# Int8 weight chunks regrouped in the first stage of a two-layer attention and feed-forward kernel, and one unrounding step moved from VectorE to ScalarE

**Profile.** How to read it: one execution, slowest core, us unless ns; L and a number is a source line. 1 busy time by engine, 2 the same in 40 slices (tenths; PEclk the granted TensorE clock), 3 DMA queues, 4 the chain that set the end, 5 groups by cost and what they waited for, 6 DMA issues and landing times.

```text
span 262.7 us, 4425 instructions
## 1 busy us (share of the span) xinstructions
PE 215.2 (82%) x1461; PEld 166.4 (63%) x1461; DVE 194.5 (74%) x442; ACT 180.2 (69%) x361; POOL 148.3 (56%) x264
## 2 busy tenths in 40 slices
PE   7694969887986799777778889899999999787574
PEld 7473858775864354223456778697979788676352
DVE  3686896977799679997776776969697977763541
ACT  1464548566873869796446878899998686965703
POOL 3252363553452149980423579696969697959450
PEclk9889877997999889997999999999999999999865
DMA  5996001101000000001001010111110102011011
GB/s 138 309 372 223 17 24 39 43 2 41 2 0 0 1 2 0 0 2 40 0 0 40 2 41 0 44 41 42 40 40 25 58 2 81 0 42 40 0 42 40
DMA packets 11897, 12.34 MB, mean 47 GB/s; under 512 B 1122, under 2 KB 11364, under 8 KB 11876
## 3 DMA queue, kind: packets, MB, share of 16 engines
q1 hardware_dynamic: 11152, 11.54, 13.1%
q10 hardware_dynamic: 724, 0.53, 1.1%
HBM read 7.87 MB, written 2.10 MB: 38 GB/s over the span
## 4 chain that ended last, share of the span: by engine, by line
DVE 31%; POOL 23%; PE 19%; ACT 12%; SPq 5%; issue 4%; DMA 4%; POOLq 0%; DVEq 0%
DVE h_max L880 7%; POOL z_all L496 4%; POOL z_all L497 4%; DMA ctx_all<-in_ctx 4%; POOL z_all L503 3%; POOL z_all L504 3%; SPq L330 3%; POOL x_all L459 3%; PE psum L1051 3%; DVE entries L908 2%; PE psum L1173 2%; PE psum L1243 2%; DVE kn_all L711 2%; ACT z_all L559 2%; DVE a L983 2%
## 5 line engine op out<-in xcount | busy, mean ns | idle before, releaser
L1051 PE MATMUL psum<-diag_bonus,entries 128*128 128x128 f32 x128 | 27.4, 319 | 4.8 <-ACT v_all L542 3.5
L1051 PEld LDWEIGHTS psum<-diag_bonus,entries 128*128 128x128 f32 x128 | 23.5, 229 | 6.8 <-ACT v_all L542 5.3
L597 ACT ACTIVATE hid<-psum,vecs,s1x 128x1024 f32<-128x1024 f32 (+1 forms) x17 | 18.8, 1151 | 3.8 <-PE psum L1127 3.6
L382 POOL TENSOR_TENSOR x_veps<-x_mv,ln_eps 128x2 f32<-128x2 f32 x16 | 8.2, 512 | 22.2 <-DVE x_mv L706 21.6
L459 POOL TENSOR_TENSOR x_all<-parts,x_all 128x256 f32<-128x256 f32 x16 | 11.8, 754 | 15.7 <-DVE parts L914 15.4
L1052 PE MATMUL psum<-cst,states 128*128 128x128 f32 x64 | 19.8, 310 | 0.0
L614 ACT ACTIVATE hid<-hid,round_bias,scale_col 128x1024 f32<-128x1024 f32 x15 | 17.6, 1234 | 2.3 <-DVE scale_col L835 2.3
L1076 PE MATMUL psum<-w1T 128*128 128x512 bf16 x63 | 16.8, 414 | 2.4 <-DVE parts L798 2.2
L625 ACT ACTIVATE psum<-psum,neg_max 128x256 f32<-128x256 f32 x32 | 14.2, 445 | 6.5 <-DVE neg_max L931 6.4
L880 DVE TENSOR_REDUCE h_max<-hid 128x1 f32<-128x1024 f32 (+1 forms) x17 | 18.3, 1150 | 0.0
L1243 PE MATMUL psum<-cst,z_all 128*128 128x128 f32 x128 | 17.1, 288 | 1.4 <-POOL z_all L504 1.4
(11 more groups left out here) (183 smaller groups left out, 658.4 us busy)
## 6 DMA issues: line engine op xcount, KB each, us to landing
ctx_all<-in_ctx SPq DMA_DIRECT2D x16, 128.0 KB, 2.4
hid<-in_L_ffn_w SPq DMA_DIRECT2D x2, 1024.0 KB, 10.7
ctx_all<-v_all SPq DMA_DIRECT2D x16, 128.0 KB, 2.0
out<-x_all SPq DMA_DIRECT2D x16, 128.0 KB, 1.7
x_all<-in_x SPq DMA_DIRECT2D x3, 512.0 KB, 11.2
x_all<-in_x SPq DMA_DIRECT2D x2, 256.0 KB, 5.3
raw_tern<-in_up_t SPq DMA_DIRECT2D x1, 512.0 KB, 9.1
raw_tern<-in_down_t SPq DMA_DIRECT2D x1, 512.0 KB, 10.2
```

Of the source, the lines that this page charges most:

```text
L597: nc.scalar.activation(hid[:, dst:dst + n], psum[:, src:src + n], ACT.Gelu, bias=b1_col[:, c:c + 1], scale=s1x[:, c:c + 1]).then_inc(gelu_ ...
L1051: mm(out, entry[:, 1:SPAN], diag_bonus[:, c, :], start=True, stop=False)
```

**Starting point.**

| what | value |
|---|---|
| time, median of 3 runs | 261.87 us (261.8 to 264.77) |
| time of the profiled execution | 264.71 us |
| its span | 262.7 us |
| mean granted clock of TensorE | 0.931 of full |
| busy share: PE, DVE, ACT, POOL | 82%, 74%, 69%, 56% |
| first stage, second stage, third stage (read from the timeline) | 0 to 88 us, 88 to 122 us, 122 to 262.7 us |

**Computes.**

```python
x = x + _wkv(w, u, _layernorm(x), ctx)            # L0_xattn: decayed softmax scan over the tokens, per feature
x = x + _dyn_quant_ffn(_layernorm(x), w1, b1, w2, b2)     # L0_ffn
x = x + _softmax_attention(_layernorm(x), ctx, Q, K, V)   # L1_xattn
x = x + _ternary_hadamard_ffn(_layernorm(x), w_up, w_down)  # L1_ffn

def _dyn_quant_linear(x, w, b):
    qx, sx = _quant_per_tensor(x)      # one int8 scale from max(abs(x)) of the whole tensor
    qw, sw = _quant_per_channel(w)     # one int8 scale per row of w
    return (qx @ qw.T) * (sx * sw) + b

def weight_quant(w):                   # ternary weights of L1_ffn
    scale = clip(mean(abs(w)), 1e-5)   # one scale per tensor
    return clip(round(w / scale), -1, 1) * scale
```

**Change tried.**

- `w1_chunks`: before, pair p had chunk p - 1 (pairs 1 to 6) and the last pair had two; now pairs 3 to 6 have two each, and the others none. Four buffers of rounded rows in place of two.
- `w1_scales` (VectorE) moves from the middle of step 1 to the end of step 2, behind `a_mix`.
- The statistics of x for sequences 8 to 15 are taken in two groups, at steps 2 and 3, in place of one at step 2; GpSimd has one group of four small operations more.
- `w2_scales` moves from the last `a_max` into step 8, and the sums of the ternary weights no longer wait for it on ScalarE.
- `diag_s2` is made by GpSimd in one operation, in place of two on VectorE in the second stage.
- The two halves of `qzT[1]` are unrounded by ScalarE after the gelus of chunks 2 and 3, in place of VectorE ahead of the first maximum.
- Two matmuls in place of four that only keep the clock, behind the first per-tensor scale; the spreading of the w2 scales (`b_spread`, `b_ternary`) moves from chunk 4 to chunk 5.

```diff
-X_GROUPS = (0, 2), (2, 4), (4, 8), (8, 16)
-B_SPREAD, B_W2 = 4, range(6, 10)
+X_GROUPS = (0, 2), (2, 4), (4, 8), (8, 12), (12, 16)
+B_SPREAD, B_W2 = 5, range(6, 10)
+W1_FIRST = 3
...
         def w1_chunks(p):
 
-            return list(enumerate(range(max(p - 1, 0), OC1 if p == PAIRS - 1 else p)))
+            return [(j, 2 * (p - W1_FIRST) + j) for j in range(2)] if W1_FIRST <= p < W1_FIRST + OC1 // 2 else []
...
-            stage_a(pool, (1, a_begin), (2, a_x2), (2, a_x2_rstd), (at_step(1), lambda: x_group(2)), (at_step(2), lambda: x_group(3)))
+            stage_a(pool, (1, a_begin), (2, a_x2), (2, a_x2_rstd), (at_step(1), lambda: x_group(2)), (at_step(2), lambda: x_group(3)),
+                    (at_step(3), lambda: x_group(4)))
+            pool.wait_ge(s2_ready, 1)
+            nc.gpsimd.tensor_tensor(diag_s2[:, :].rearrange("p (c o) -> p c o", c=KC), ident.unsqueeze(1).to_broadcast([P, KC, P]),
+                                    s12[:, OC1:OC1 + KC].unsqueeze(2).to_broadcast([P, KC, P]), ALU.mult).then_inc(diag_s2_ready, 1)
...
-                    act.wait_ge(w1_turned, max(o - 1, 0))
-                    nc.scalar.activation(w1_rows[o % 2], raw_w1[:, o * DIM:(o + 1) * DIM], ACT.Identity, bias=round_bias[:, :],
+                    act.wait_ge(w1_turned, max(o - 3, 0))
+                    nc.scalar.activation(w1_rows[o % 4], raw_w1[:, o * DIM:(o + 1) * DIM], ACT.Identity, bias=round_bias[:, :],
...
-            act.wait_ge(s2_ready, 1)
             act.wait_ge(tern_in, 32)
             for i in range(2):
                 nc.scalar.activation(tern_abs_out[:, i * HID1:(i + 1) * HID1], raw_tern[:, i * HID1:(i + 1) * HID1], ACT.Abs,
                                      accum_out=tern_sum[:, i:i + 1]).then_inc(tern_abs, 1)
+            act.wait_ge(s2_ready, 1)
...
+                    if r == 0 and c in (2, 3):
+                        half = c - 2
+                        act.wait_ge(qz_turned, 2 + half + 1)
+                        nc.scalar.activation(qzT[1][:, :, half * BANK:(half + 1) * BANK],
+                                             bank16(4 + 2 * half, KC * 2 * BANK, 0, KC).rearrange("p (c t) -> p c t", c=KC)[:, :, 0:BANK],
+                                             ACT.Identity, bias=unround_bias[:, :], scale=LOW_SCALE).then_inc(qzT_ready, 1)
...
             def a_max(h, p):
                 if p == PAIRS - 1:
-                    w2_scales()
...
-                    (2, a_x2_stats), (0, a_den), (at_step(2), lambda: x_group(3)), (at_step(1), w1_scales), (at_step(PAIRS), lambda: w2_absmax(1)),
-                    (1, a_parts), (1, a_mix))
+                    (2, a_x2_stats), (0, a_den), (at_step(2), lambda: x_group(3)), (at_step(3), lambda: x_group(4)), (at_step(PAIRS), lambda: w2_absmax(1)),
+                    (at_step(PAIRS), w2_scales), (1, a_parts), (1, a_mix), (at_step(2), w1_scales))
...
             b_round(1, 1)
-            w2_diagonal()
-            b_turned(1, 0)
-            b_turned(1, 1)
...
-            keep_clock(4, 1, w1T[:, 0, 0:P], w1T[:, 0, 0:BANK])
+            keep_clock(2, 1, w1T[:, 0, 0:P], w1T[:, 0, 0:BANK])
```

More of the change, by code:

```diff
@@ L138, in build @@
         raw_w1, raw_w2 = unused(0, OC1 * DIM), unused(OC1 * DIM, KC * HID1)
-        w1_rows = [unused(OC1 * DIM + KC * HID1 + h * DIM, DIM) for h in range(2)]
-        tern_abs_out = unused(OC1 * DIM + KC * HID1 + 2 * DIM, 2 * HID1)
+        w1_rows = [unused(OC1 * DIM + KC * HID1 + h * DIM, DIM) for h in range(4)]
+        tern_abs_out = unused(OC1 * DIM + KC * HID1 + 4 * DIM, 2 * HID1)
         raw_tern = sb("raw_tern", [P, 2 * HID1])
@@ L763, in w2_scales @@
                 nc.vector.reciprocal(s12i[:, part], s12[:, part]).then_inc(s2_ready, 1)
[L765 to L768, removed]
             def a_entries(h, p):
@@ L1069, in w1_turn @@
                     for c in range(KC):
-                        last = tr(bank16(4 * h + 2, P, j * DIM + c * P), low(w1_rows[o % 2][:, c * P:(c + 1) * P]), ident16[:, :])
+                        last = tr(bank16(4 * h + 2, P, j * DIM + c * P), low(w1_rows[o % 4][:, c * P:(c + 1) * P]), ident16[:, :])
                     last.then_inc(w1_turned, 1)
```

**Predicted.** It saw no engine full in the first stage, VectorE bounding step 2, and ScalarE becoming the second stage's limit. About +3 us in the first stage and -2.5 in the second gave 262.4 us, 80% range 259.0 to 265.5.

**After the run.** Change in run time: +2.2%.

The changed kernel takes 268.15 us (median of four runs, 266.73 to 269.47) against 262.03 us: a ratio of 1.022, 95% interval 1.0176 to 1.0264, so 4.6 to 6.9 us slower. Its profiled execution took 269.47 us, span 267.4 us. Each ratio here is to the kernel before as timed alongside (its medians ran from 262.03 to 263.57 us) and leaves out the slow runs, those over 1.5% above the fastest of their kernel.

The account below looks back on a forecast made before the run.

Parts of the forecast that it names:

- +3 us in the first stage: First stage: later maximum, extra w1 copies and roundings outweigh the split statistics; sum about +3 us.
- "2.6 us on" for the maximum: End of step 2, VectorE: the w1 maximum and two small successors come ahead of the next scan, adding 2.6 us.
- 1.6 us off for splitting the statistics of sequences 8 to 15: Step 2, VectorE: half the statistics move to step 3, where VectorE waited for TensorE; about 1.6 us off the path.
- 1.4 us for the copies and 0.5 for the roundings of two chunks per pair: Steps 4 to 7: one more w1 copy each, about 1.4 us; rounding two chunks may add 0.5.
- "So little returns": Last step: two copies go, 0.72 us, but VectorE is busy without a gap and gets the w2 scales, so little returns.
- -2.5 us for the second stage: Second stage: fewer clock matmuls and less VectorE work, against more on ScalarE; about -2.5 us, not all reaching the third stage.
- a VectorE operation on 128 single cells that took 2.84 us: Second stage: this operation, which ended when GpSimd's additions ended, comes later and waits less.
- 0.6 us of clock matmuls on the path: Second stage, TensorE: half of the four clock matmuls goes, of which about 0.6 us was on the path.
- "ScalarE becomes the limit": Second stage: ScalarE gains two unroundings at about the gelus' 1.17 us each and becomes the limit.
- VectorE's earlier start: Second stage: VectorE loses two unroundings (1.29 us) and the diagonals, so the maxima start 1.9 us earlier.
- The forecast of +0.5: Whole kernel: about +3 us in the first stage and about -2.5 us in the second; 262.4 us predicted.

**Why the prediction was wrong.**

The forecast was 262.4 us with a range of 259.0 to 265.5, the sum of about +3 us in the first stage and -2.5 in the second. The kernel took 268.15 us against 262.03 (ratio 1.022).

The main cause is the w1 maximum at the end of step 2. With it put back into step 1, and nothing else undone, the kernel took 263.89 us, 1.0053 of the kernel before; with a second, unused maximum then added at the end of step 2 it took 268.22 us, 1.0217. The place alone costs 4.3 us of the 5.8 that the ratio stands for. Two steps of the forecast failed: it priced this place at 2.6 us, and it took 2.5 us off for the second stage, where the runs show no gain.

- *"2.6 us on" for the maximum: right place, too small.* That length is there: in the changed kernel's chain 2.21 us of maximum and its two small operations stand between VectorE's division with its successor and the scan. The time lost is 4.3 us; the two intervals leave that open by about 2 us either way (an estimate from them), while the eight runs of the two kernels with a late maximum took 266.73 to 269.47 us and the ten with it in step 1 alone 263.32 to 265.91. In the traces, each of one execution, the late scan leaves TensorE idle for 3.34 us (3.51 with the unused second maximum, 0.35 with the one in step 1 alone), and the 24 matmuls behind it then take 5.26 us (5.25; 3.75 without), because the granted clock stays at 0.50 all through instead of rising half way. The Trainium skill, in "TensorE: Matmul & The Clock Gate", Part 1, says that the rate follows how busy the engine has been recently; these traces agree, with 3.34 us idle ahead of a stretch granted 0.50. The last step, from the product of pair 7 to its division, is longer too: 11.65 and 11.66 us with a late maximum, 10.21 without. But neither belongs to the late maximum alone: in two traces of the kernel before, one with its whole w1 schedule put back and one with the maximum back in step 1, the 24 matmuls took 2.73 to 5.25 us, and the last step took 10.31 us in one trace of the kernel before and 11.19 in the other. So the times speak for a cost above its own length, though the intervals alone do not settle it; how the 1.7 us divide between late scan, clock and chance stays open.

- *1.6 us off for splitting the statistics of sequences 8 to 15: right, as far as can be seen.* With the maximum in step 1 and one chunk per pair as before, the rest of the change kept, VectorE's products of keys and values of pairs 2 and 3 stood 8.21 us apart, against 9.99 in both traces of the kernel before, 1.8 us less, and the kernel 0.9957 (0.9915 to 0.9999) of the time before, about 1.1 us less. The split was not run alone: the traces show its size, the time only that what is left of the change gains, and barely.

- *1.4 us for the copies and 0.5 for the roundings of two chunks per pair: right within what can be measured.* From pair 4 to pair 7 these products stood 8.57, 8.58 and 9.09 us apart; with one chunk per pair the last two were 8.21 each. The extra copy is 0.36, and the last of these steps shows 0.5 of rounding more. Between the kernels with two chunks per pair and with one, the maximum in step 1 in both, lie 2.5 us in time (1.0053 and 0.9957) and 2.0 from the product of pair 2 to the last division (54.10 and 52.08). "So little returns" in the last step held as well: 10.21 us without the two copies there, 10.31 with them. The sum left out that steps 2 and 3 lose their copy; no gain shows there (8.37 and 8.89 us without, 8.21 and 8.58 with).

- *-2.5 us for the second stage: wrong, no gain reached the time.* The second-stage part of the change alone on the kernel before (half of z unrounded by ScalarE, the diagonal on GpSimd, two clock matmuls) took 262.41 us, ratio 1.0005 (0.9961 to 1.005). The forecast counted a VectorE operation on 128 single cells that took 2.84 us, and 0.6 us of clock matmuls on the path, from an execution of 264.71 us while the median was 261.87; in a second trace, of 261.37 us, the same operation took 0.80, the clock matmuls released nothing, and the whole stage took 28.53 us instead of 31.30. The changed kernel's stage takes 28.67. "ScalarE becomes the limit" was right for the first maxima: they start 1.2 us earlier after the scale than in that second trace (5.04 us instead of 6.23) and then wait 3.2 us for the gelus. The step that failed is to let VectorE's earlier start count as time without adding what ScalarE gains, 1.10 and 1.12 us for the two unroundings: its last gelu ends 24.8 us after the scale, against 23.2 in that second trace (25.6 in the first). One thing stays open: from the second scale to the end the two traces of the kernel before took 141.2 and 141.0 us, the changed kernel 143.5, and the kernel with the maximum back in step 1 143.8, so what the second stage gains over the slower trace may in part be given back there.

In sum, +4.3 for the place of the maximum, +2.5 for two chunks per pair and -1.1 for all the rest make 5.7, against a measured ratio of 1.022, 5.8 us of 262. That they meet is no further proof, as each is the difference of one run from the next. The forecast of +0.5 lacks 2.5 us of the second stage, 1.7 of the maximum, 0.6 of the chunks and 0.5 of the rest.

**What to carry to other kernels.**

Before an operation is moved, ask whose wait it fills now: the w1 maximum was free ahead of a wait for a load (with one there and an unused one at the end of step 2 the kernel took 268.22 us, with the late one alone 268.15) and cost 4.3 us in front of a scan that starts a step, 1.7 more than its own length. A large wait in one trace is worth a second trace before it is counted as a gain, above all when the profiled execution is longer than the median. And when work is moved from one engine to another, the gain ends where the other engine now ends, so work out that end first.

**What the runs showed of the hardware that was not expected.**

- A VectorE operation with two operands in SBUF (the one on 128x1 cells that took 2.84 us) can be held for several GpSimd instructions in a row. In the first trace of the kernel before it ended at 106.44 us, when the sixteen additions of GpSimd (95.29 to 106.42, about 0.70 us each) had ended; in the second it took 0.80 in the middle of them; in the changed kernel 0.54, again ending with the additions (110.23 and 110.21). The Trainium skill, in "SBUF — State Buffer", "SBUF: two separate sides", says that such an operation and a GpSimd instruction that reads SBUF exclude each other for a whole instruction; the traces agree that it is held, and the 2.84 us are four additions' worth, not one.

- Making the diagonal on GpSimd seems to have a small price. It runs right behind the operation that releases VectorE's last two normalisations, beside them, and these take 1.02 us together instead of 0.73; from their start to the per-tensor scale the changed kernel takes 3.41 us, the kernel before 3.14. No run moved the diagonal alone. The timeline of the changed kernel:

```profile
91.79 0.61 POOL L438 TENSOR_TENSOR diag_s<-cst,s 128x256 f32<-128x256 f32 x1
91.86 1.02 DVE L820 TENSOR_SCALAR z_all<-x_all,x_mv,x_rstd 128x256 f32<-128x256 f32 x2 [1.08 <-POOL x_rstd L385]
```

- With the second-stage part alone and six more clock matmuls ahead of the third stage, its first eight score matmuls took 1.99 us, and the time did not follow (ratio 1.0003, interval 0.9964 to 1.0042). That the six brought this about is not shown: without them the same eight took 2.87 us in the changed kernel and 3.39 with the maximum back in step 1, but 1.99 with the whole w1 schedule of before and in both traces of the kernel before.
